# Narrow fp32r products in place of fp32 turns, and one rounding moved to ScalarE

### Which function is being tuned?

```python
# layer 0: weight + adapter (rank 32, one of 5), then the best of 8 experts (rank 16)
c = x @ W0.T + b0 + ((x @ A0[label0]) @ B0.T) * 0.5
logits = c @ route_w.T
x = x + ((one_hot(argmax(logits)) * max(logits))[..., None] * (c @ A.T)) @ Bw.T
# layer 1: weight + adapter (rank 16, one of 16), then 2 of 8 experts (rank 16) over a base
c = x @ W1 + (x @ A1[label1]) @ B1[label1]
p = softmax(c @ W_router.T); keep the best 2, scaled to sum 1
x = x + c @ W_base.T + b_base + ((combine * (c @ A_stack.T)) @ B_stack.T) * 2
```

### What was edited?

The constant `g0` product reads and writes 136 columns instead of 256. The rank vectors are turned by a plain product with an fp32r copy of the identity instead of the transposing mode with the fp32 identity; GpSimd makes that copy. The high part of the layer-1 adapter `lora_b1_s` is made on ScalarE, ahead of `high_m1(2, 0)`, instead of on VectorE. The gated vectors are turned as before.

```diff
+        ident_r = sb("ident_r", [P, P], F32R)
...
+            pool.wait_ge(const_step, 3)
+            pool.tensor_copy(ident_r[:, :], ident[:, :]).then_inc(ident_rounded, 1)
             pool.memset(u0[:, :, :].bitcast(F32), 0.0).then_inc(zeroed, 1)
...
+            def turn_split(dst, src, start=True):
+
+                return pe.matmul(dst, src, ident_r[:, :], start=start, stop=True, skip_group_check=True)
...
             def turn_u0(q, side):
                 pe.wait_ge(u0_low, 2 * q + side + 1)
-                turn(bank_l0[side][:, U0_T:U0_T + P], u0[:, side, :].bitcast(F32), start=False).then_inc(u0t_filled, 1)
+                turn_split(bank_l0[side][:, U0_T:U0_T + P], u0[:, side, :], start=False).then_inc(u0t_filled, 1)
...
-                pe.matmul(bank_l0[side][:, 0:2 * P], u0_t[:, side, :], g0[:, :], start=False, stop=True,
+                pe.matmul(bank_l0[side][:, 0:SIDE], u0_t[:, side, :], g0[:, 0:SIDE], start=False, stop=True,
                           skip_group_check=True).then_inc(l0_ready, 1)
...
-                turn(bank_x1_u1[:, side * P:(side + 1) * P],
-                     u1[:, side, :, :].rearrange("p r n -> p (r n)").bitcast(F32)).then_inc(u1t_filled, 1)
+                turn_split(bank_x1_u1[:, side * P:(side + 1) * P],
+                           u1[:, side, :, :].rearrange("p r n -> p (r n)")).then_inc(u1t_filled, 1)
...
-            pe.wait_ge(const_step, 6)
+            pe.wait_ge(ident_rounded, 1)
             turn_u0(0, 0)
...
+            pe.wait_ge(const_step, 6)
             turn_gated0(0, 0)
...
             copy(exp_b0_s[HIGH][:, :, :].rearrange("p c n -> p (c n)"), exp_b_n[:, 0, :]).then_inc(exp_b0_high, 1)
+            act.wait_ge(lora1_gathered, 16 * B)
+            copy(lora_b1_s[HIGH][:, :, :, :], lora1_g[:, :, 1, :, :].rearrange("p b c r -> p c r b")
+                 ).then_inc(lora_b1_high, 1)
             high_m1(2, 0)
...
             sum_m1(2, 0)
-            dve.wait_ge(lora1_gathered, 16 * B)
-            dve.tensor_copy(lora_b1_s[HIGH][:, :, :, :], lora1_g[:, :, 1, :, :].rearrange("p b c r -> p c r b")
-                            ).then_inc(lora_b1_high, 1)
             dve.wait_ge(lora_b1_high, 1)
             low(lora_b1_s[LOW][:, :, :, :], lora1_g[:, :, 1, :, :].rearrange("p b c r -> p c r b"),
                 lora_b1_s[HIGH][:, :, :, :]).then_inc(lora_b1_low, 1)
```

More of the change, by code:

```diff
@@ L152, in adaln_ffn_kernel @@
         nought_ready = sem("nought_ready")
+        ident_rounded = sem("ident_rounded")
         labels_in, exp_b_in, b_base_in, lora1_gathered, w1_rest_in = (
```

### What does the profiler show before the change?

How to read it: one execution, slowest core, us unless ns; L and a number is a source line. 1 busy time by engine, 2 the same in 40 slices (tenths; PEclk the granted TensorE clock), 3 DMA queues, 4 the chain that set the end, 5 groups by cost and what they waited for, 6 DMA issues and landing times.

```text
span 90.3 us, 1708 instructions
## 1 busy us (share of the span) xinstructions
PE 85.2 (94%) x578; PEld 82.7 (92%) x578; DVE 54.7 (61%) x208; ACT 32.1 (36%) x93; POOL 24.2 (27%) x50
## 2 busy tenths in 40 slices
PE   5999999999799999999999999999999999999950
PEld 5987999999699999999999999999999999998940
DVE  0032999359674871529399468559549489458670
ACT  5173886832214730331334140416130415222200
POOL 7996012999941004504000200400200200000000
PEclk9999999999999999999999999999999999999999
DMA  2999999942520049930004603030003021000324
GB/s 24 351 367 360 377 404 371 249 166 85 139 66 0 0 131 297 198 59 4 0 0 109 240 7 116 0 116 0 0 0 116 7 75 44 0 0 0 116 90 143
DMA packets 7018, 10.90 MB, mean 121 GB/s; under 512 B 738, under 2 KB 4322, under 8 KB 7010
## 3 DMA queue, kind: packets, MB, share of 16 engines
q1 hardware_dynamic: 7010, 10.80, 37.5%
HBM read 7.70 MB, written 2.10 MB: 109 GB/s over the span
## 4 chain that ended last, share of the span: by engine, by line
PE 89%; DVE 6%; issue 1%; ACT 0%; DVEq 0%
PE acc L382 50%; PE layer L463 8%; PE layer L382 6%; PE acc L437 5%; PE bank_x_u L558 4%; PE bank_x_u L382 3%; PE layer L415 3%; PE layer L374 2%; DVE lora_b_s L813 2%; PE acc L528 1%; PE bank_gated L374 1%; PE bank_x_u L374 1%; DVE lora_b_s L1048 1%; PE layer L474 1%; PE bank_gated L415 1%; PE bank_x_u L424 1%
## 5 line engine op out<-in xcount | busy, mean ns | idle before, releaser
L382 PE MATMUL acc<-m_b,x_t 128*128 128x408 f32 x84 | 17.6, 352 | 0.0
L382 PEld LDWEIGHTS acc<-m_b,x_t 128*128 128x128 f32 x84 | 15.1, 188 | 0.0
L382 PE MATMUL acc<-cat_w_s 128*128 128x392 f32 (+1 forms) x78 | 13.6, 323 | 0.0
L382 PEld LDWEIGHTS acc<-cat_w_s 128*128 128x128 f32 x78 | 12.0, 188 | 0.3
L382 PE MATMUL acc<-m_a,x_t 128*128 128x256 f32 x84 | 12.2, 284 | 0.0
L382 PEld LDWEIGHTS acc<-m_a,x_t 128*128 128x128 f32 x84 | 11.2, 190 | 0.1
L320 POOL CAST m_b<-lora_g 128x64 fp32r<-128x64 f32 x8 | 2.6, 327 | 28.9 <-PE acc L382 28.9
L463 PE MATMUL layer<-m,x_t 128*128 128x168 f32 x64 | 10.3, 306 | 0.0
L813 DVE TENSOR_TENSOR cat_w_s<-cat_w_n,cat_w_s 128x512 fp32r<-128x512 f32 (+2 forms) x9 | 5.9, 693 | 6.8 <-ACT cat_w_s L681 6.8
L463 PEld LDWEIGHTS layer<-m,x_t 128*128 128x128 f32 x64 | 9.4, 190 | 0.1
L681 ACT ACTIVATE x_t<-x_f 128x512 fp32r<-128x512 f32 x8 | 5.1, 632 | 8.4 <-DVE x_f L899 8.2
(11 more groups left out here) (110 smaller groups left out, 151.9 us busy)
## 6 DMA issues: line engine op xcount, KB each, us to landing
x_t<-in_x_turned_dram SPq DMA_DIRECT2D x4, 512.0 KB, 4.3
cat_w_n<-in_cat_w_dram SPq DMA_DIRECT2D x4, 452.0 KB, 5.1
out_dram<-y SPq DMA_DIRECT2D x7, 256.0 KB, 2.0
w_cat_n<-in_w_cat_dram SPq DMA_DIRECT2D x4, 340.5 KB, 8.0
g_stack<-g SPq DMA_DIRECT2D x3, 196.0 KB, 4.9
cat_w_n<-in_cat_w_dram SPq DMA_DIRECT2D x1, 512.0 KB, 9.5
lora_a_g<-in_lora_a_dram SPq DMA_DIRECT2D x8, 64.0 KB, 2.0
exp_b_n<-in_exp_b_dram SPq DMA_DIRECT2D x1, 512.0 KB, 8.6
```

What stands on the lines that cost most here:

```text
L382: last = pe.matmul(dst, left[a], right[b], start=start and n == 0, stop=stop and n == 2, skip_group_check=True)
```

### How fast was the old version?

| | |
|---|---|
| median of 3 runs | 92.06 us (91.48 to 92.1) |
| the profiled execution | 92.09 us, its span 90.3 us |
| TensorE busy | 85.2 us (94%), 578 instructions |
| VectorE busy | 54.7 us (61%) |
| ScalarE busy | 32.1 us (36%) |
| GpSimd busy | 24.2 us (27%) |
| granted TensorE clock | 1.000 of full speed (2.4 GHz) |
| chain that ended last | TensorE 89%, VectorE 6% |

### What was predicted before the run?

TensorE, busy in 85.2 of 90.3 us, was taken to bound the kernel. 92.06 - 0.62 (hole) - 1.2 (narrow products) = 90.2 us, given as 90.6 for a possible weight-load floor, range 90.0 to 93.8.

### Did it help?

The edit saved 1.3% of the run time.

The changed kernel took 90.5 us (median of 10 runs, 90.06 to 91.12) beside 91.61 us for the kernel before on the same chip (10 runs, 91.48 to 92.1): ratio 0.9865, 95% interval 0.9836 to 0.9895. That is 1.24 us less (0.96 to 1.50). The profiled execution took 90.54 us with a span of 88.7, against 92.09 and 90.3.

A forecast was written before the change was run, and what follows sets the result against it.

The forecast's parts named there:

- the narrow products: 16 turns of rank vectors and 8 correction products, each 0.05 us shorter as narrow fp32r products: 1.2 us in all.
- The hole: TensorE's wait before the first turns, for VectorE's low part of the rank vectors: all 0.62 us would go.
- The step that failed: Fp32r streams one column a clock; if so for narrow products, turns fall from 0.11 us, corrections from 0.115: 1.2 us.
- floor set by the weight loads: Some of the gain on turns and corrections may run into this floor, so 90.6 us was said instead of 90.2.
- a turn takes two clocks a column: Old turns of rank vectors, 0.11 us for 128 columns, were read as streaming at half the fp32r rate.
- The strongest rival: Turns and corrections under 256 columns stream at four clocks a column, adding 2.5 us: 93.9 us; slower was given 0.26.

The follow-up runs named there:

- the unread tile: Kernel before with the rounding moved to ScalarE, plus the tile `ident_r` allocated but neither written nor read: 91.0 us beside 91.73, ratio 0.99.
- the blocks: Changed kernel with 16 added products per column width behind its last ones, results unread: 0.176 us each for 392 columns, 0.119 for 256, 0.109 for 136.

### Why was the prediction right, and one of its terms wrong?

The forecast was 90.6 us (range 90.0 to 93.8), faster by over 1% with a chance of 0.5; measured were 90.5 us and a gain of 1.24 us, 1.35%. The time fell where it was forecast, but of its two terms the larger one, the narrow products, failed. That the number came out so near is luck: a gain at the end of the launch that nobody forecast, a hole that was worth more than its idle time, and a start value 0.45 us too high stood in for it.

**The main cause is the move of the rounding from VectorE to ScalarE.** In the kernel before, VectorE rounds the layer-1 adapter (1.02 us), subtracts (1.69 us) and only then makes the low part of the rank vectors, while TensorE waits 0.62 us. With the move alone, the work from the layer-1 weight products to the last additions took 66.88 to 66.91 us in four profiled executions (two of them with the unread tile beside it), against 67.70 before and 66.91 with the whole change: the same 0.8 us. With the whole change and only the rounding back on VectorE it took 67.86 us, behind a hole of 0.83 us.

**The hole was worth more than its idle time.** The forecast gave it 0.62 us. The stretch around it got shorter by 6.15 - 5.29 = 0.86 us. Behind the idle time, the first pair of turns took 0.41 us where later pairs take 0.22; without the hole, with the old turns, that pair took 0.22. So 0.62 + 0.19 = 0.81 us. The other 0.05 us is the short row of the narrow pair, which the row behind it pays back (0.76 us against 0.71 with the move alone). The 0.19 us doesn't depend on how long the engine stood: in one execution of the whole change, with the tile allocated last, it stood for 0.03 us, the pair took 0.41 us again, and the stretch to the last additions took 67.06 us instead of 66.78 and 66.91.

**The step that failed: "if that holds for narrow products, a turn falls to about 0.06 and a correction to 0.065", 24 products and 1.2 us.** The rows do show 0.06 us for a single turn, and nothing is gained: the product behind it is longer by 0.05 us. Two turns and their follower take 0.40 us before and after, and two token pairs (28.3 us) came out 0.02 us shorter after than before, with 12 narrowed products in them. Measured by itself, an fp32r product of 256 columns paces at 0.119 us, of 136 at 0.109 us, of 64 columns at 0.110 us, the fp32r turn at 0.109 and the transposing turn at 0.109: no form of turn is cheaper than the other. With 64 weight columns instead of 128, the 136-column product paced at 0.064 us. So an fp32r product whose columns stream faster than the next weights load is bound by that load. The forecast named a "floor set by the weight loads" and gave it 0.4 us of 1.2; it takes all of it. (By the blocks, a correction narrowed from 256 to 136 columns could gain 0.010 us, 0.08 us for eight; the traces of the kernel don't show even that.) The forecast's reading that a turn takes two clocks a column fails with it: its 0.11 us is the same floor.

The Trainium skill, "TensorE: Matmul & The Clock Gate", section "LDWEIGHTS (loading the stationary operand)", gives a load as the number of weight columns divided by 1.2 in ns, and says that the columns count, not the contraction; for 128 columns that is an estimate of 107 ns by the page. This case's 0.109 us agrees, and so does the fall to 0.064 us with 64 columns, where the 136 streaming columns set the pace themselves: at the pace of the block of 392 columns, 0.176 us, they need an estimated 0.061 us.

**The strongest rival was wrong too.** It said that fp32r products under 256 columns stream at four clocks a column, 0.23 us for a correction and 93.9 us in all. The block of 136 columns ran in less than half of that.

**A gain that nobody forecast made up for the failed term.** The end of the launch, from the last addition to the last instruction, is 2.54 us instead of 2.90. That is 0.35 us of the gain. In nine profiled executions it is 2.87 to 2.91 us in the four without GpSimd's copy of the identity and 2.52 to 2.55 in the five with it, among them one that has the copy, unread, with the old turns and products. That the added copy, together with its wait and its semaphore, sets it is shown by traces; these three were not tried apart. Adding the unread copy could not be told apart in time from the tile alone (ratios 0.9883 and 0.99 with intervals of 0.01), because the start of a launch varied between 17.15 and 19.49 us in the profiled executions. The place is shown too: between GpSimd's last two semaphore instructions stand 0.43 to 0.44 us without the copy and 0.085 to 0.086 with it, and no other part of the end differs by more than 0.04 us. Why a copy at 2.8 us does this is only argued: without it an 8 KB instruction load begins 0.6 us after the last recorded instruction, with it that queue makes one load more within the launch and none behind it. An added GpSimd instruction may move the places at which its code is fetched; no run here tells whether GpSimd waits for such a load at the end.

The sum is then 0.81 (hole and restart) + 0.35 (end) + nothing for the products = 1.16 us, and 1.24 was measured. The start was 0.37 us shorter in the one profiled execution, but it varies far more than that (17.15 to 19.49 us) among kernels whose start is nearly the same, so nothing is put down to it.

The split of the gain is less sure than its sum. It rests on traces, and the kernel before was profiled once. By time the move alone gained 0.41 and 0.35 us (ratios 0.9955 and 0.9962), and 0.92 us with the unread tile beside it (0.99); the interval of the second, 0.06 to 0.63 us, does not reach 0.81. The hole was 0.62 us in one of the two profiled executions that have it and 0.83 in the other, so in the median launch it may be smaller than either. And the changed kernel with the tile allocated last had a median of 90.22 us beside 90.86 with the move and the unread copy, although their ends are alike; the intervals (0.9805 to 0.9912 and 0.9832 to 0.9933) overlap, and the work between start and end shows no such gap. Whether a few tenths of a us lie in the start stays open.

The forecast also started from a median of three runs, 92.06 us; ten runs gave 91.61. With that start and the sum as forecast, 1.8 us, it would have said 89.8.

### What carries over to other kernels?

A short row does not mean a short product: look at the row behind it, and add up the pair before and after. Where every fp32r product loads its own 128 weight columns, 0.109 us was the least it cost at full clock, so fewer streaming columns under 256 buy next to nothing (0.119 to 0.109 us) and fewer weight columns do. This says nothing of fp32 products, which take two instructions: in this kernel eight instructions of 168 columns took 1.14 us, 0.143 each, more than an fp32r product of 256. A hole in a saturated engine is worth its idle time plus the restart (here 0.19 us), and one way to close it is to hand one link of the chain that ends it to an engine that is idle just then.

### What did the runs show of the hardware that was not expected?

- The floor scales with TensorE's clock. With the granted clock at 0.50 (1.2 GHz), 16 transposing turns took 3.43 us, 0.214 each; at 1.00 (2.4 GHz) 1.75 us, 0.109 each.
- The clock fell although TensorE was busy without a gap. Behind 3.5 us of fp32r products of 136 and then 64 columns the granted clock fell from 1.00 to 0.50, at the start of the block of fp32r turns (0.59 is the mean of the stretch in which it fell). It came back within the block of 136 columns on 64 weight columns and was at 1.00 when products of 392 and 136 columns alternated. With blocks of 392 columns between the narrow ones it stayed at 1.00:

```profile
91.70:93.40 1.70, 1.70 (x18) 1.00 0.00 0
93.50:95.00 1.50, 1.50 (x10) 0.59 0.00 0
95.00:96.50 1.50, 1.50 (x9) 0.50 0.00 0
...
101.40:103.60 2.20, 2.20 (x16) 1.00 0.00 0
```

- The end of a launch can depend on a GpSimd instruction more than 80 us earlier: 2.9 or 2.5 us, with no value between, in nine executions. The whole difference stands between GpSimd's last two semaphore instructions.
- A stop of TensorE of 0.03 us cost as much restart, 0.19 us on the first pair of turns, as one of 0.62 or 0.83 us.
